# Products with V in pairs of key tiles, and fixed slots for the two feed-forward products

## The chip, the cores and the metric

The kernel runs on one core of a Trainium2 chip as one launch. The metric is the device time of that core in microseconds. Engines are named as in the profile: PE (TensorE), DVE (VectorE), ACT (ScalarE), POOL (GpSimd), SP (SyncE, here the queue of most transfers).

## The reference

`x` has 8 sequences of 512 tokens with 256 features. Two layers each do an attention of `x` to a context of 512 tokens (16 heads of 16 features) and a feed-forward block with 1024 hidden features. The first layer's feed-forward block keeps 4 of 16 blocks of hidden features for each token, chosen by a router, and uses relu; the second uses gelu.

```python
x = x + xattn0(layernorm(x), ctx, ctx, mask)      # q,k,v projections, softmax(q k^T / 4) v, output projection
x = x + ffn0(layernorm(x))                        # h = relu(x w1 + b1) on the top 4 of 16 blocks; y = h w2 + b2
x = x + xattn1(layernorm(x), ctx, ctx)
x = x + ffn1(layernorm(x))                        # h = gelu(x w1 + b1); y = h w2 + b2
```

## The kernel before, in words

A run is one sequence in one layer (16 runs), a group is four heads of a run (4 groups a run, 64 in all). The program is a list of steps t, written out by hand for each engine; a step has eight slots, s = 0 to 7, and every engine goes through the slots in order. In each slot of steps 0 to 65 PE does two kinds of scores: two key scores (L523, 49 rows) of the group of two steps ago, transposed so that ACT's exponential (L721) gives probabilities with keys on the partitions, and two query scores (L508, 48 rows) of this step's group, of which DVE takes the maximum of each row (L841). So a slot has two exponentials and two maxima. A step's maxima are turned by one small matmul in slot 1 of the next step (the max row, L544). A row of the key operand later subtracts them.

Between these, a slot's other work stands in the code's order (function `step`): a first triple of the second product, the max row, transposes of the normalised tokens (L552), projections of queries and keys (L564), router logits (L596), values (L575), output projection (L587), the first product, the other triples, and the product with V. The product with V (`times_v`, L537) multiplies one key tile's probabilities with V for four heads: in the profile eight matmuls of 32 columns. Four key tiles make a group, and ACT takes the result out of its one bank (`take_o`, L754) in slot 2. The first product of the feed-forward block (`first_product`, L622 and L627) makes 128 hidden features for 512 tokens: six matmuls and one that adds the router's penalties. The second product (`second_product`, L640) is done in triples, three matmuls for 128 tokens; a block of a run is eight first products and 32 triples. Between both, ACT applies relu (L773) and POOL splits the result in two halves (L1080, L1082).

With r the run, layer 0's first products stand in steps 12 to 43, four steps a run. The function `place_second` puts the triples: not nearer than three slots behind their first product, not nearer than two slots behind the last triple of the run before, and no more in a slot than its room. In the second layer the feed-forward blocks follow in a tail behind the last group, where this change moves nothing. Counted by t modulo 4: values stand in slot 2 of step 0 and slot 6 of step 1, the output projection in slot 6 of step 0 and slot 2 of step 1, transposes in slots 0 and 4 of step 1, projections in slots 0 and 4 of steps 2 and 3; steps 2 and 3 also hold the transposes (slots 3 and 5) and the router's work (slots 1, 3, 7) of the feed-forward block.

Results of all these matmuls, apart from the two products that accumulate, go to a ring of PSUM banks: five banks while the second product's two are in use (steps 12 to 44), seven otherwise. The program plans the ring ahead (`turn_tables`): each result takes the bank that should be empty first by a table of times in slots, and PE waits until its former content has been taken by ACT (`kdrained`) or DVE (`qdrained`). ACT and DVE take scores first; values, output projections, projections, logits and hidden blocks are taken behind the scores of the slot after. `BANK` and `BEFORE` hold the plan.

Of the kernel before, what the change touches and what calls it, by code (L numbers as in the profile page):

```python
# [29 lines left out]
def need(eng, sem, value, least):  # L30
    if least > 0:
        eng.wait_ge(sem, value)


def merged(nc, ins, out, B, S, D, FF):
# [10 lines left out]
    TB = S // P  # L46
# [5 lines left out]
    NG = RUNS * TB  # L52
# [4 lines left out]
    SM_LAG, MR_LAG, KS_LAG, OE_LAG = 0, 1, 2, 3  # L57
    LOAD, STATS, TURN, PROJ, VAL, OUT = -6, -4, -3, -2, 0, 8
    F_STATS, F_TURN, F_START = 9, 10, 12
    F_SLOTS = (0, 4, 8, 12, 18, 22, 26, 30)  # L60
    T_FIRST = -6
    TAIL = NG + 2
    T_LAST = TAIL + B + 1
# [6 lines left out]
    def run_of(g):  # L70
        return g // TB

    def at_step(t, first):

        r, rest = divmod(t - first, TB)
        return r if rest == 0 and 0 <= r < RUNS else None

    def group_at(t, lag):
        return t - lag if 0 <= t - lag < NG else None

    def ffn_at(t, first, tail_first):

        r, rest = divmod(t - first, TB)
        if rest == 0 and 0 <= r < B:
            return r
        r = t - (TAIL + tail_first) + B
        return r if B <= r < RUNS else None

    def pv_at(t, s):

        if s % 2 == 0:
            return None
        n = 4 * t + (s // 2) - 4 * KS_LAG - 1
        return divmod(n, TB) if 0 <= n < NG * TB else None

    def half_at(t, s, first, slots):

# [8 lines left out]
    def first_slot(r, c):  # L106

        return 8 * (TB * r + F_START) + F_SLOTS[c] if r < B else 8 * (TAIL + r - B) + c

    F_AT = {first_slot(r, c): (r, c) for r in range(RUNS) for c in range(NC)}  # L110

    def place_second():

        placed, u = {}, 0
        for r in range(RUNS):
            for c in range(NC):
                if r < B:
                    u = max(u, first_slot(r, c) + 3)
                if r < B and c == 0 and r > 0:
                    u = max(u, done + 2)  # L120
                for tt in range(TB):
                    if r >= B:
                        u = first_slot(r, c) + 1
                    else:
                        while len(placed.get(u, ())) >= (0 if u % 32 in F_SLOTS else 1 if u % 2 == 0 else 2):
                            u += 1
                    placed.setdefault(u, []).append((r, c, tt))
                    done = u
        return placed
# [91 lines left out]
    with ExitStack() as ctx:  # L221
# [263 lines left out]
        def _(pe):  # L485
# [30 lines left out]
            def key_scores(g, kt, pair, masked):  # L516
                if kt == 0 and pair == 0:
                    pe.wait_ge(mdm[g % 2], 32 * (g // 2 + 1))
                q, k = (stack_at(g // 2, kind) + 2 * (g % 2) + pair for kind in range(2))
                for a in range(2):  # L520
                    rows = slice(64 * a, 64 * a + KROWS)
                    out_ap = bank_of(("e", g, kt, 2 * pair + a))
                    last = pe.matmul(out_ap, stack[rows, k, kt * P:(kt + 1) * P], stack[rows, q, :],  # L523
                                     start=True, stop=not masked)
                    if masked:
                        last = pe.matmul(out_ap, identb[:, :], maskT[:, kt, :], start=False, stop=True)
                    last.then_inc(kfilled, 1)

            def times_v(g, kt):
                n, r = TB * g + kt, run_of(g)  # L530
                pe.wait_ge(kdrained, KD["e", g, kt, G - 1] + 1)
                if kt == 0:
                    need(pe, oev, g, g)
                    if g % TB == 0:
                        pe.wait_ge(qdrained, QD["v", r, 1] + 1)
                for j in range(G):
                    last = pe.matmul(ps_o[32 * j:32 * (j + 1), :], v_sb[:, r % 2, kt * H + (g % TB) * G + j, :],  # L537
                                     probs[:, n % 3, j, :], start=(kt == 0), stop=(kt == TB - 1))
                last.then_inc(pvd, 1)

            def max_rows(g):
                pe.wait_ge(qdrained, QD["s", g, TB - 1, 1, 1] + 1)
                bank = bank_of(("m", g))
                pe.matmul(bank[0:G * TB, 0:P], nmax[:, g % 2, :], identb[:, :], start=True, stop=True).then_inc(kfilled, 1)  # L544
# [101 lines left out]
            def step(t, masked):  # L646
                for s in range(8):
                    g = group_at(t, KS_LAG)
                    if g is not None:
                        key_scores(g, s // 2, s % 2, masked and g < NG // 2)  # L650
                    g = group_at(t, SM_LAG)
                    if g is not None:
                        query_scores(g, s // 2, s % 2, masked and g < NG // 2)
                    seconds = S_AT.get(8 * t + s, [])
                    lead = 1 if t < TAIL else 0
                    for r, c, tt in seconds[:lead]:
                        second_product(r, c, tt)
                    g = group_at(t, MR_LAG)
                    if g is not None and s == 1:
                        max_rows(g)  # L660
                    r = at_step(t, TURN)
                    if r is not None and s in (0, 4):
                        turn("x", "a", r, s // 4)
                    for m in range(2):
                        r = at_step(t, PROJ + m)
                        if r is not None and s in (0, 4):
                            project(r, m, s // 4)
                    r = ffn_at(t, F_TURN, -1)
                    if r is not None and s in (3, 5):
                        turn("y", "f", r, s // 4)  # L670
                    r = ffn_at(t, F_TURN + 1, 0)
                    if r is not None and r < B and s == 1:
                        logits(r)
                    at = half_at(t, s, VAL, V_SLOTS)
                    if at is not None:
                        project_v(*at)
                    at = half_at(t, s, OUT, O_SLOTS)
                    if at is not None:
                        project_o(*at)
                    if r is not None and r < B and s == 3:  # L680
                        turn_logits(r)
                    if r is not None and r < B and s == 7:
                        turn_penalties(r)
                    if 8 * t + s in F_AT:
                        first_product(*F_AT[8 * t + s])
                    for r, c, tt in seconds[lead:]:
                        second_product(r, c, tt)
                    if pv_at(t, s) is not None:
                        times_v(*pv_at(t, s))

            pe.wait_ge(setup_g, G_IDENT)
            for t in range(T_FIRST, PROJ):
                step(t, False)
# [474 lines left out]
```

## Time and profile before

| | us |
|---|---|
| median of 3 runs (lowest, highest) | 1390.28 (1389.57, 1391.27) |
| profiled execution, its span | 1390.4, 1388.3 |
| PE busy | 1296.0 (93%) |
| DVE busy | 846.7 (61%) |
| ACT busy | 787.5 (57%) |
| POOL busy | 592.6 (43%) |

The span is the time from the first to the last instruction of the profiled execution, and the shares are of that span. A matmul's end is modelled, so start to start is the better measure of what one block of matmuls costs PE.

### The profile page before, as it was taken

How to read it: one execution, taken by the hardware profiler on the slowest of the kernel's cores; microseconds unless marked ns; L12 is line 12 of the kernel's file. 1: busy time of each engine (PE TensorE's matmuls, PEld its weight loads, DVE VectorE, ACT ScalarE, POOL GpSimd, SP SyncE). 2: the span in 40 equal slices, each digit the busy share in tenths (PEclk: the TensorE clock that was granted, in tenths of full speed). 3: DMA queues.
4: the chain of work that ended last, by engine and by line, in shares of the span. 5: the costliest groups of instructions: out<-in, count | busy, mean ns of one | idle time of the engine just before them, and what ended most of it. 6: DMA issues, size and time to landing. Idle time of an engine off the chain costs nothing. (4 is left out here: it accounts for less than half of the span.)

```text
span 1388.3 us, 22400 instructions
## 1 busy us (share of the span) xinstructions
PE 1296.0 (93%) x7670; PEld 625.3 (45%) x7670; DVE 846.7 (61%) x1601; ACT 787.5 (57%) x1490; POOL 592.6 (43%) x707
## 2 busy tenths in 40 slices
PE   3799999999999999999999999999999999999998
PEld 1322335444454544445444444323233233888887
DVE  3887866465565655655565565678778784344442
ACT  1277675555545555555555555576767778444443
POOL 6454453635436454454534543334433203543440
PEclk8699999999999999999999999999999999999999
DMA  5454542322413224232141321435435331000000
GB/s 153 95 130 134 136 121 62 88 48 84 101 55 89 44 74 102 64 89 50 63 100 47 90 59 53 100 105 146 125 89 123 107 83 56 26 30 16 31 16 31
DMA packets 107251, 111.62 MB, mean 80 GB/s; under 512 B 19840, under 2 KB 86144, under 8 KB 107136
## 3 DMA queue, kind: packets, MB, share of 16 engines
q1 hardware_dynamic: 95872, 93.11, 26.9%
q10 hardware_dynamic: 11264, 17.05, 3.6%
q8 instruction: 64, 1.05, 0.3%
q14 instruction: 51, 0.42, 0.1%
HBM read 63.21 MB, written 46.66 MB: 79 GB/s over the span
## 5 line engine op out<-in xcount | busy, mean ns | idle before, releaser
L841 DVE TENSOR_REDUCE nmax<-ps 128x1 bf16<-128x512 f32 x1024 | 652.7, 687 | 388.0 <-PE ps L508 386.4
L721 ACT ACTIVATE probs<-ps 128x512 f32<-128x512 f32 x1024 | 551.5, 597 | 430.6 <-PE ps L523 428.9
L537 PE MATMUL ps_o<-probs,v_sb 128*32 128x512 f32 x2048 | 272.9, 604 | 10.1 <-ACT oraw L754 6.4
L640 PE MATMUL ps<-w,hT 128*128 128x256 f32 x1536 | 244.7, 293 | 15.1 <-DVE x_sb L894 6.7
L640 PEld LDWEIGHTS ps<-w,hT 128*128 128x128 f32 x1536 | 201.3, 188 | 94.0 <-issue 71.7
L508 PE MATMUL ps<-stack 48*128 48x512 f16 x1024 | 216.6, 384 | 21.7 <-DMA stack<-img 16.4
L622 PE MATMUL ps<-xnTf,w 128*128 128x512 f32 x768 | 207.9, 406 | 4.5 <-ACT probs L721 3.4
L523 PE MATMUL ps<-stack 49*128 49x512 f16 x1024 | 203.5, 386 | 4.6 <-ACT probs L721 3.8
L523 PEld LDWEIGHTS ps<-stack 49*128 49x128 f16 x1024 | 49.8, 93 | 315.7 <-issue 168.4
L622 PEld LDWEIGHTS ps<-xnTf,w 128*128 128x128 f32 x768 | 134.7, 188 | 50.8 <-issue 17.7
L773 ACT ACTIVATE h<-ps,b 128x512 f32<-128x512 f32 x128 | 88.3, 690 | 97.3 <-PE ps L622 77.0
L886 DVE TENSOR_TENSOR hT<-h,hT 128x512 fp32r<-128x512 f32 x64 | 60.2, 940 | 127.2 <-ACT hT L778 127.2
L1080 POOL CAST hT<-h 128x512 fp32r<-128x512 f32 x64 | 39.0, 609 | 193.2 <-ACT h L773 193.2
L1056 POOL CAST qhl<-q 128x512 f16<-128x512 f32 x64 | 39.0, 610 | 153.9 <-ACT q L748 150.5
L1022 POOL TENSOR_SCALAR rstd<-mv 128x4 f32<-128x4 f32 x32 | 7.7, 242 | 188.5 <-DVE mv L876 188.5
L508 PEld LDWEIGHTS ps<-stack 48*128 48x128 f16 x1024 | 57.1, 95 | 62.2 <-DMA stack<-img 17.2
L1082 POOL TENSOR_TENSOR hT<-h,hT 128x512 fp32r<-128x512 f32 x64 | 81.3, 1270 | 5.2
L1065 POOL TENSOR_TENSOR oT<-num,rbc 128x512 f32<-128x512 f32 x32 | 40.9, 1278 | 94.3 <-DMA num<-oscr 94.3
L1058 POOL TENSOR_TENSOR qhl<-q,qhl 128x512 f16<-128x512 f32 x64 | 74.1, 1158 | 5.1
L1035 POOL TENSOR_SCALAR xn<-x_sb,rstd 128x256 f32<-128x256 f32 x128 | 73.7, 588 | 5.5 <-issue 5.3
L537 PEld LDWEIGHTS ps_o<-probs,v_sb 128*32 128x32 f32 x2048 | 41.1, 108 | 59.4 <-issue 24.1
L575 PE MATMUL ps<-wv,cT 128*128 128x256 f32 x256 | 66.5, 405 | 0.0
(81 smaller groups left out, 1074.5 us busy)
## 6 DMA issues: line engine op xcount, KB each, us to landing
img<-qhl SPq DMA_DIRECT2D x192, 128.0 KB
stack<-img SPq DMA_DIRECT2D x64, 384.0 KB, 5.9
oscr<-oraw ACTq DMA_DIRECT2D x64, 256.0 KB, 3.9
cT<-in_ctx SPq DMA_DIRECT2D x16, 512.0 KB, 3.7
rbc<-rscr SPq DMA_DIRECT2D x32, 256.0 KB
num<-oscr SPq DMA_DIRECT2D x32, 256.0 KB
x_sb<-in_x SPq DMA_DIRECT2D x8, 512.0 KB, 4.7
wraw<-in_L_ffn_w SPq DMA_DIRECT2D x32, 128.0 KB, 3.6
```

Source lines behind the costliest of these rows:

```text
L508: last = pe.matmul(out_ap, stack[rows, q, qt * P:(qt + 1) * P], stack[rows, k, :], start=True, stop=not masked)
L523: last = pe.matmul(out_ap, stack[rows, k, kt * P:(kt + 1) * P], stack[rows, q, :], start=True, stop=not masked)
L537: last = pe.matmul(ps_o[32 * j:32 * (j + 1), :], v_sb[:, r % 2, kt * H + (g % TB) * G + j, :], probs[:, n % 3, j, :], start=(kt == 0), sto ...
L575: last = pe.matmul(bank[:, tt * D:(tt + 1) * D], cT[:, k, at], wv[:, k, :], start=(k == 0), stop=(k == KT - 1))
L622: last = pe.matmul(bank, w1[:, a, k, c * P:(c + 1) * P], xnTf[:, r % 2, b, k, :], start=(m == 0), stop=(r >= B and m == 5))
L640: last = pe.matmul(ps_y[:, tt // 2, tt % 2, :], hT[:, c % 2, a, tt * P:(tt + 1) * P], w2[:, b, c, :], start=(c == 0 and m == 0 and tt % 2 ...
L721: act.activation(probs[:, e % 3, j, :], ps[:, BANK["e", g, kt, j], :], ACT.Exp, scale=1.0 / DH**0.5).then_inc(kdrained, 1)
L773: act.activation(h32[:, :], ps[:, BANK["h", r, c], :], ACT.Relu if r < B else ACT.Gelu, bias=b1[:, layer_of(r), c:c + 1]).then_inc(kdraine ...
L841: dve.tensor_reduce(nmax[:, g % 2, c:c + 1], ps[:, BANK["s", g, qt, pair, a], :], AX_X, ALU.max).then_inc(qdrained, 1)
L1035: pool.tensor_scalar(xn[:, tt, :], x_sb[:, rows_of(r) + tt, :], rstd[:, 2, tt:tt + 1], rstd[:, 1, tt:tt + 1], ALU.add, ALU.mult).then_inc( ...
L1058: pool.tensor_tensor(qhl[:, kind, 1, :], q32[:, :], qhl[:, kind, 0, :], ALU.subtract).then_inc(qlo, 1)
L1082: pool.tensor_tensor(hT[:, c % 2, 1, :], h32[:, :], hT[:, c % 2, 0, :].bitcast(F32), ALU.subtract).then_inc(hlo, 1)
```

## The change

Products with V of two key tiles stand together in slots 1 and 5 (`pv_at` gives a list): key tiles 2 and 3 of the group before in slot 1, and 0 and 1 of the next in slot 5. The first product stands in slots 0 and 4 of all four steps, where it used to stand in slots 2 and 6 of the last two. Triples of the second product may stand in slots 2 and 6 (two) and 3 and 7 (three) alone. Since the ring is planned from the order, its bank numbers change too.

```diff
-    F_SLOTS = (0, 4, 8, 12, 18, 22, 26, 30)
+    F_SLOTS = tuple(range(0, 8 * TB, TB))
+    S_ROOM = (0, 0, 2, 3, 0, 0, 2, 3)
...
     def pv_at(t, s):
-        if s % 2 == 0:
-            return None
-        n = 4 * t + (s // 2) - 4 * KS_LAG - 1
-        return divmod(n, TB) if 0 <= n < NG * TB else None
+        if s not in (1, 5):
+            return ()
+        n = 4 * t + (s // 2) - 4 * KS_LAG - 2
+        return [divmod(n + i, TB) for i in range(2)] if 0 <= n < NG * TB else ()
...
-                        while len(placed.get(u, ())) >= (0 if u % 32 in F_SLOTS else 1 if u % 2 == 0 else 2):
+                        while len(placed.get(u, ())) >= S_ROOM[u % 8]:
                             u += 1
...
-                    if pv_at(t, s) is not None:
-                        times_v(*pv_at(t, s))
+                    for product in pv_at(t, s):
+                        times_v(*product)
```

The built order on PE in a step of the first-product stretch, slots 0 (from its transpose) to 2 of a step 1 (t modulo 4); the names in a row are result and operands. Before:

```order
L552 MATMUL ps<-ident_sb,xn 128x128 x4
L622 MATMUL ps<-xnTf,w 128x512 x6
L627 MATMUL ps<-penT,spread 128x512
L523 MATMUL ps<-stack 128x512 x2
L508 MATMUL ps<-stack 128x512 x2
L640 MATMUL ps<-w,hT 128x256 x3
L544 MATMUL ps<-identb,nmax 16x128
L640 MATMUL ps<-w,hT 128x256 x3
L537 MATMUL ps_o<-probs,v_sb 32x512 x4
L523 MATMUL ps<-stack 128x512 x2
L508 MATMUL ps<-stack 128x512 x2
L640 MATMUL ps<-w,hT 128x256 x3
```

The same slots of the change, whose line numbers are one higher:

```order
L553 MATMUL ps<-ident_sb,xn 128x128 x4
L623 MATMUL ps<-xnTf,w 128x512 x6
L628 MATMUL ps<-penT,spread 128x512
L524 MATMUL ps<-stack 128x512 x2
L509 MATMUL ps<-stack 128x512 x2
L545 MATMUL ps<-identb,nmax 16x128
L538 MATMUL ps_o<-probs,v_sb 32x512 x8
L524 MATMUL ps<-stack 128x512 x2
L509 MATMUL ps<-stack 128x512 x2
L641 MATMUL ps<-w,hT 128x256 x3
L588 MATMUL ps<-wo,oT 128x256 x4
L641 MATMUL ps<-w,hT 128x256 x3
```

The triples around the max row have moved to later slots, and the max row stands right behind the scores, with a pair behind it.

PE in slots 0 to 2 of a step 2, from the projection in slot 0. Before:

```order
L564 MATMUL ps<-xnT,wq 128x512 x2
L523 MATMUL ps<-stack 128x512 x2
L508 MATMUL ps<-stack 128x512 x2
L640 MATMUL ps<-w,hT 128x256 x3
L544 MATMUL ps<-identb,nmax 16x128
L537 MATMUL ps_o<-probs,v_sb 32x512 x4
L523 MATMUL ps<-stack 128x512 x2
L508 MATMUL ps<-stack 128x512 x2
L622 MATMUL ps<-xnTf,w 128x512 x6
L627 MATMUL ps<-penT,spread 128x512
```

And in the change:

```order
L565 MATMUL ps<-xnT,wq 128x512 x2
L623 MATMUL ps<-xnTf,w 128x512 x6
L628 MATMUL ps<-penT,spread 128x512
L524 MATMUL ps<-stack 128x512 x2
L509 MATMUL ps<-stack 128x512 x2
L545 MATMUL ps<-identb,nmax 16x128
L538 MATMUL ps_o<-probs,v_sb 32x512 x8
L524 MATMUL ps<-stack 128x512 x2
L509 MATMUL ps<-stack 128x512 x2
L641 MATMUL ps<-w,hT 128x256 x3
```

The first product has moved from slot 2 to slot 0, behind the projection; ACT then takes two results of slot 0 behind the exponentials of slot 1.

PE in an attention-only stretch, from the transpose in slot 4 of a step 1 to the projection in slot 0 of the step after. Before:

```order
L552 MATMUL ps<-ident_sb,xn 128x128 x4
L523 MATMUL ps<-stack 128x512 x2
L508 MATMUL ps<-stack 128x512 x2
L537 MATMUL ps_o<-probs,v_sb 32x512 x4
L523 MATMUL ps<-stack 128x512 x2
L508 MATMUL ps<-stack 128x512 x2
L575 MATMUL ps<-wv,cT 128x256 x4
L523 MATMUL ps<-stack 128x512 x2
L508 MATMUL ps<-stack 128x512 x2
L537 MATMUL ps_o<-probs,v_sb 32x512 x4
L523 MATMUL ps<-stack 128x512 x2
L508 MATMUL ps<-stack 128x512 x2
```

And in the change:

```order
L553 MATMUL ps<-ident_sb,xn 128x128 x4
L524 MATMUL ps<-stack 128x512 x2
L509 MATMUL ps<-stack 128x512 x2
L538 MATMUL ps_o<-probs,v_sb 32x512 x8
L524 MATMUL ps<-stack 128x512 x2
L509 MATMUL ps<-stack 128x512 x2
L576 MATMUL ps<-wv,cT 128x256 x4
L524 MATMUL ps<-stack 128x512 x2
L509 MATMUL ps<-stack 128x512 x2
L524 MATMUL ps<-stack 128x512 x2
L509 MATMUL ps<-stack 128x512 x2
L565 MATMUL ps<-xnT,wq 128x512 x2
```

The product with V of slot 7 has moved away from between the scores and stands in a pair, in slot 5 or in slot 1 of the next step.

## Rows read from the trace of the kernel before

**Rows 1.** The page's engines: busy us, share of the span, instructions.

```profile
PE 1296.0 (93%) x7670; PEld 625.3 (45%) x7670; DVE 846.7 (61%) x1601; ACT 787.5 (57%) x1490; POOL 592.6 (43%) x707
```

**Rows 2.** Busy time by stretch: first-product stretch, attention-only steps.

```profile
core 0: us, PE busy (x) PEld busy (x) DVE busy (x) ACT busy (x) POOL busy (x), PEclk, DMA share, GB/s
632.00:718.00 86.00, 84.15 (x491) 39.83 (x491) 49.79 (x104) 47.00 (x91) 40.05 (x46) 1.00 0.28 69
987.00:1043.00 56.00, 52.37 (x321) 16.39 (x316) 44.58 (x79) 39.64 (x79) 21.91 (x30) 1.00 0.46 115
```

**Rows 3.** Timeline of PE, first-product stretch: start, us, instruction, [idle before].

```profile
650.33 0.66 PE L552 MATMUL ps<-ident_sb,xn 128*128 128x128 f32 x4
650.87 1.67 PE L622 MATMUL ps<-xnTf,w 128*128 128x512 f32 x6
652.38 0.39 PE L627 MATMUL ps<-penT,spread 128*128 128x512 bf16 x1
652.70 0.39 PE L523 MATMUL ps<-stack 49*128 49x512 f16 x2
652.92 0.38 PE L508 MATMUL ps<-stack 48*128 48x512 f16 x2
653.24 0.62 PE L640 MATMUL ps<-w,hT 128*128 128x256 f32 x3
653.86 0.22 PE L544 MATMUL ps<-identb,nmax 128*16 128x128 bf16 x1
654.01 0.61 PE L640 MATMUL ps<-w,hT 128*128 128x256 f32 x3
654.55 1.06 PE L537 MATMUL ps_o<-probs,v_sb 128*32 128x512 f32 x8
655.55 0.39 PE L523 MATMUL ps<-stack 49*128 49x512 f16 x2
...
658.90 0.97 PE L640 MATMUL ps<-w,hT 128*128 128x256 f32 x6
659.80 1.07 PE L537 MATMUL ps_o<-probs,v_sb 128*32 128x512 f32 x8
```

**Rows 4.** Timeline of PE four steps later: the same max row.

```profile
739.84 0.22 PE L544 MATMUL ps<-identb,nmax 128*16 128x128 bf16 x1
```

**Rows 5.** Timeline of PE: a slot in which a transpose waits.

```profile
678.40 0.39 PE L523 MATMUL ps<-stack 49*128 49x512 f16 x2
...
679.57 0.63 PE L552 MATMUL ps<-ident_sb,xn 128*128 128x128 f32 x4 [0.56 <-ACT probs L721]
```

**Rows 6.** Timeline of ACT in the same slot.

```profile
678.82 1.09 ACT L721 ACTIVATE probs<-ps 128x512 f32<-128x512 f32 x2 [0.79 <-PE ps L523]
679.79 0.69 ACT L773 ACTIVATE h<-ps,b 128x512 f32<-128x512 f32 x1
```

**Rows 7.** Timeline of DVE in an attention-only step: two maxima, the values.

```profile
1024.67 1.29 DVE L841 TENSOR_REDUCE nmax<-ps 128x1 bf16<-128x512 f32 x2 [1.17 <-PE ps L508]
1025.87 0.68 DVE L848 TENSOR_TENSOR v_sb<-ps,bv_b 128x512 f32<-128x512 f32 x1
```

**Rows 8.** Timeline of PE in attention-only steps, a period from 991.57 on.

```profile
991.57 1.98 PE L564 MATMUL ps<-cT,wk 128*128 128x512 f32 x4
...
1012.22 0.63 PE L552 MATMUL ps<-ident_sb,xn 128*128 128x128 f32 x4 [0.53 <-DVE x_sb L857]
...
1019.47 0.63 PE L552 MATMUL ps<-ident_sb,xn 128*128 128x128 f32 x4 [0.53 <-DVE x_sb L857]
1020.03 0.39 PE L523 MATMUL ps<-stack 49*128 49x512 f16 x2
...
1022.10 1.99 PE L575 MATMUL ps<-wv,cT 128*128 128x256 f32 x8
1024.03 0.39 PE L523 MATMUL ps<-stack 49*128 49x512 f16 x2
...
1026.70 1.96 PE L564 MATMUL ps<-xnT,wq 128*128 128x512 f32 x4 [0.53 <-ACT probs L721]
...
1047.48 1.98 PE L564 MATMUL ps<-cT,wk 128*128 128x512 f32 x4
```

## The prediction

> **What bounds the kernel now.** I read the page's table of engines first: PE is busy 93% of the span and no other engine over 61% [rows 1]. Then the busy time by stretch, since the kernel has two kinds of four-step period [rows 2]. In the first-product stretch (steps 12 to 43, five banks) PE is busy 84.15 of 86.0 us and DVE and ACT little over half: PE's own chain of matmuls sets the time. In the attention-only steps (before 12 and from 45 on, seven banks) PE is busy 52.4 of 56.0 us, but DVE 44.6 and ACT 39.6, so PE also waits for banks that they empty. Then PE's timeline of both. The reader should see in it that in the first-product stretch one block starts where the one ahead ends, with work of the feed-forward between the scores and every product with V [rows 3]. The same max row comes again 85.98 us later, at 739.84 [rows 4]: that is the period.
>
> The profiled execution took 1390.4 us, its span 1388.3, the median of the runs shown is 1390.28; the sum is made against 1390.4.
>
> **What PE saves in a first-product period.** PE works in three tilings: scores (48 or 49 rows), full-array work, products with V (32 columns). Query scores follow key scores after 0.22 us, without a change; the next block follows the query scores after 0.32 us [rows 3]. A change so costs about 0.1 us. Counted in the order, 32 slots hold 80 changes before and 64 after, because eight pairs stand in place of sixteen single products: 1.6 us. The second product in triples costs 0.54 us for three matmuls ahead of a product with V and 0.90 for six [rows 3], 0.12 a matmul; the 0.18 over three of them is the change and about 0.1 for the first weights, which nothing covers. Entries into full-array work fall from 32 to 25: 0.7 us. The max row in the middle of two triples makes them last 1.31 us instead of 0.90; that goes in two of four steps: 0.8 us. The second key tile of a pair has no row; beyond the saved change I take 0.05 us, halfway between 0 and 0.1, eight times: 0.4 us. PE's idle 1.9 us of a period may all go. Sum of the gains: 5.4 us a period.
>
> The Trainium skill, page TensorEngine Tiling (Array Packing), section Tiling Modes, says that a change of tiling mode drains TensorE. The trace agrees with 0.1 us a change; by that rule alone this change could only gain, and the time would be the first rival's below.
>
> **What takes the place of the idle time.** Before, a slot of the first-product stretch held two of these blocks beside its scores or one large one (2.85 us from 652.70 to 655.55 [rows 3]). Now the work is lumped: scores with a first product (and a projection, which used to have slots of its own), scores with a pair, scores with one or two triples, scores with three. A slot always asks four banks for its scores, and a bank comes free at a time counted from the slot's start:
> - From the key scores to a transpose that takes the first exponential's bank: 1.17 us [rows 5].
> - ACT's next instruction after the two exponentials starts 0.97 us after them, and ends 2.08 us after the key scores [rows 5, 6]. I take 2.2 for a projection's or the logits' bank.
> - Two maxima take 1.20 us to the next start and the addition of V's bias 0.68 [rows 7]. The key scores of that slot start at 1024.03 and the block that needs V's bank at 1026.70, so 2.67 us, and for a score block, which needs no fresh weights, 2.6 [rows 7, 8]. The output projection is emptied by the same chain.
>
> Walking the new order with these, the bank names taken from the program's ring planner, for the 32 slots:
> 1. The max row, in slot 1, used to stand behind a triple. Now it stands right behind the scores, at 0.54, and needs a bank of the same slot: 1.17 in two steps, 0.63 late. With a projection and a first product in slot 0, two of five banks are still held, and it waits for a maximum (0.9 late); in the step with the logits these wait for the projection's bank (2.2 instead of 0.86, 1.3 late). Sum 3.5 us. Behind it on PE stand the pair and everything else.
> 2. In slot 5 of the two steps with projections the last query scores wait for the slot's first exponential, 0.85 late: 1.7 us.
> 3. The bank of V or of the output projection (slots 2 and 6) is next needed by query scores in slot 4 or 0. Slot 3 or 7 with three triples lasts about 1.8 us (0.54 of scores, 0.54 and 6 times 0.12), so these scores would start at 2.0, and wait until 2.6: 0.6 late, three times. Once the slot is empty of triples, because a block's first triple may not stand nearer than two slots behind the last one of the block before: the first product then starts 2.9 us after slot 3 instead of 1.0, 1.9 late. Sum 3.7 us; before, this wait is in the idle 1.9.
> 4. The logits' bank in slot 3 (0.8), short slots with one triple ahead of slots 3 and 7 (0.15, four times) and DVE's queue behind the last addition of the block (0.3): 1.7 us.
>
> New waits 10.6 us, gains 5.4: 5.2 us a period longer, and 8 periods: **42 us**.
>
> **The attention-only steps.** From a projection at 991.57 to the same one at 1047.48 a period is 55.9 us [rows 8]. Transpose to transpose takes 7.25 us (1012.22 to 1019.47), and from there to the projection 7.23 [rows 8]. In the second, the product with V in slot 7 lies inside DVE's 2.67 us and costs nothing; the one in slot 5 costs its own time. After the change slot 5 holds both: transpose 0.56, scores and pair 2.44 (0.54 and 1.9), scores and V 2.47 (1022.10 to 1024.03 is 1.93 of it), then the same 2.67: 8.1 us, 0.9 longer, in both stretches. The four slots between a step's pair and the next (6, 7, 0, 1, scores alone where step 0 has neither transpose nor projection) hold 8 maxima at 0.60 us: the max row can start only 3.8 us after slot 6, while the scores alone need 1.9, and a matching lump follows slot 3. From 991.57 to the transpose at 1012.22, 20.65 us, I get 22.6: 2.0 longer. The three stretches to 1047.48, 20.8 us, grow by 0.8 since four score slots' banks are asked at once. Sum 4.6 us a period. There are four full such periods late, and the early and last steps, with fewer projections, count as 2.6: **30 us**. The tail is not moved.
>
> The Trainium skill, page TensorEngine Tiling (Array Packing), section Performance Considerations, says that tiling speeds TensorE but not the emptying of PSUM, which can become the limit. The trace agrees: DVE's two maxima of a slot take 1.29 us [rows 7] where the four score matmuls need 0.54 us. The rule speaks against bunching score slots, and the sum above already holds what that costs.
>
> **Sum.** 1390.4 + 42 + 30 = 1462 us.
>
> **Unknowns.** The pair: its second tile may cost what a single one does (nothing saved beyond the change) or 0.1 less; over 128 pairs at most 6 us either way. The walk's waits: the least is what rows show directly, the max row's 0.63 in each step and 0.6 behind V and the output projection four times, 4.9 us a period, which the gains would cancel: then the first-product stretch stays as it is, and 1390.4 + 30 is 1420 us. The most adds the chain through POOL of the third rival.
>
> **Rivals.**
> - *Faster: the changes of tiling decide.* If the ring hides the waits (banks come free before the lumps need them), 5.4 us a period remain, 43 us, and in the attention-only steps four changes fewer in 33 steps, 13 us, which gives 1334 us. For it speaks that PE's own chain binds now. Against it stands the transpose's wait of 1.17 us for an exponential of its own slot [rows 5], which the new order makes regular. It decides below 5.4 us of new waits a period and with none in the other steps. With half the gain about 1362 us. Chance 0.08.
> - *A small loss:* half the walk's waits, with the attention-only loss, 1390 to 1424 us: 0.10.
> - *Larger loss through POOL.* With projection and first product in one slot, ACT takes the projection ahead of the hidden block and POOL both at once; the walk has the hidden block ready just ahead of its triple. If it comes 1 us late in four slots a period, 32 us: 1494 us. Against it: POOL is busy 43% [rows 1]. Chance 0.10.
> - *No effect* would need gains and waits to cancel in both stretches: 0.02.
>
> **How the numbers follow.** Forecast (1424 to 1485 us) 0.70. The range over all, 1420 to 1496, leaves out the faster rival, most of the no-effect case and part of the small loss. A change under 0.2% can't be told from none here: faster 0.08, same 0.02, slower 0.90.
>
> **What would show it.** Right: the period between max rows in the first-product stretch grows from 86.0 to about 91 us; the max row stands about 1.2 us behind its key scores, with idle time ahead of it put down to an exponential; pairs last 1.9 us; PE's idle share grows while its busy time falls; DVE's additions end the waits in slots 4 and 0; the attention-only period grows to about 60.5 us. Wrong: periods at or below 86 and 56 us, or waits on POOL's halves ahead of the second product.

## The result, and the profile after

The changed kernel takes 1501.24 us (median of 4 runs, 1499.19 to 1506.69) against 1390.42 (4 runs, 1389.57 to 1391.27): a ratio of 1.0803, 95% interval 1.0773 to 1.0834. The profiled execution took 1499.2 us, 108.8 more than the one before; the forecast was 1462 with a range to 1496.

The page of the kernel after: busy time of the engines, and the clock granted to TensorE in 40 slices, in tenths of full speed.

```profile
PE 1347.9 (90%) x7670; PEld 666.8 (45%) x7670; DVE 847.9 (57%) x1601; ACT 786.6 (53%) x1490; POOL 591.0 (39%) x707
PEclk8699999999999999999999999998999999999999
```

Against [rows 1], DVE, ACT and POOL are busy as long as before. PE is busy 52 us longer with the same instructions, and that is the surprise: an order with fewer changes of tiling should not lengthen its busy time. The mean granted clock is 0.960 of full speed, before 0.988. The slices hardly show it; the steps do. A step or period in which the granted clock lies below 1.00 is said here to hold a fall.

Busy time and granted clock of the kernel after by stretch, cut at max rows: first three long stretches (up to the first-product stretch, that stretch, the attention-only steps behind it), then steps of the first-product stretch, then six attention-only steps.

```profile
core 0: us, PE busy (x) PEld busy (x) DVE busy (x) ACT busy (x) POOL busy (x), PEclk, DMA share, GB/s
51.90:224.43 172.53, 156.34 (x811) 52.12 (x810) 122.05 (x229) 102.43 (x206) 77.45 (x101) 0.91 0.42 109
224.43:947.45 723.02, 671.87 (x3889) 332.95 (x3889) 394.22 (x799) 375.25 (x717) 319.01 (x364) 0.99 0.27 69
947.45:1264.38 316.93, 283.22 (x1555) 93.80 (x1556) 220.00 (x383) 191.72 (x383) 81.57 (x106) 0.93 0.36 92
...
590.25:611.86 21.61, 19.38 (x117) 9.98 (x118) 13.78 (x28) 11.01 (x22) 7.35 (x11) 1.00 0.35 75
...
657.73:680.55 22.82, 20.93 (x122) 9.54 (x123) 12.08 (x33) 12.26 (x25) 10.74 (x10) 1.00 0.43 105
680.55:703.34 22.79, 20.56 (x117) 10.54 (x118) 13.89 (x28) 11.02 (x22) 7.34 (x11) 0.93 0.25 48
...
1065.25:1078.26 13.01, 11.87 (x72) 3.35 (x71) 9.76 (x17) 10.41 (x22) 6.06 (x9) 1.00 0.65 152
1078.26:1093.80 15.54, 13.34 (x86) 5.38 (x86) 13.16 (x27) 8.92 (x19) 8.75 (x17) 1.00 0.62 131
1093.80:1112.95 19.15, 16.77 (x91) 6.27 (x89) 11.59 (x19) 9.77 (x21) 3.57 (x2) 0.91 0.23 71
1112.95:1127.13 14.18, 13.61 (x76) 3.96 (x74) 9.95 (x16) 10.13 (x21) 3.53 (x4) 1.00 0.23 74
...
1141.80:1158.99 17.19, 14.99 (x86) 5.49 (x86) 13.17 (x27) 8.93 (x19) 5.99 (x8) 0.90 0.35 77
...
1178.09:1193.91 15.82, 15.25 (x75) 4.27 (x74) 9.95 (x16) 10.12 (x21) 3.53 (x4) 0.89 0.21 66
```

The same attention-only steps of the kernel before (those that begin at 1065.25 to 1112.95 after):

```profile
986.80:998.91 12.11, 11.45 (x71) 2.73 (x70) 9.87 (x17) 9.94 (x21) 5.61 (x8) 1.00 0.62 160
998.91:1013.31 14.40, 13.09 (x85) 4.93 (x85) 12.97 (x27) 9.58 (x20) 7.19 (x13) 1.00 0.72 152
1013.31:1029.13 15.82, 14.76 (x92) 5.53 (x90) 11.59 (x19) 9.95 (x21) 5.57 (x6) 1.00 0.29 86
1029.13:1042.70 13.57, 12.97 (x75) 3.20 (x73) 10.06 (x16) 10.07 (x21) 3.54 (x4) 1.00 0.23 70
```

Two things are to be seen. The three attention-only steps at full clock are longer than before by 0.6 to 1.1 us: these are the waits that the prediction walked. And the same step comes out longer again where the clock is below 1.00, with the same instructions: 14.18 us at 1.00 and 15.82 at 0.89, or 15.54 and 17.19. What is lacking of the clock (0.11 of 15.82 us is 1.74) is nearly what is lost (1.64). In the first-product stretch less is lost: 22.79 us at 0.93 against 21.61, which is 1.18 where 1.60 is lacking. Summed over all steps (length times one minus the clock), it is 16.2 us up to 224.43, 9.7 in the first-product stretch and 22.4 behind it; before, 4.5, 0 and 0. So at most 43.8 of the 108.8 us go with the clock.

PE's timeline after, in the first-product stretch and then in attention-only steps, the first at full clock and the next with a fall: start, us, instruction, [idle before].

```profile
607.37 0.39 PE L524 MATMUL ps<-stack 49*128 49x512 f16 x2
608.16 0.39 PE L509 MATMUL ps<-stack 48*128 48x512 f16 x2 [0.40 <-DVE x_sb L858]
608.48 0.66 PE L553 MATMUL ps<-ident_sb,xn 128*128 128x128 f32 x4
...
656.24 0.39 PE L524 MATMUL ps<-stack 49*128 49x512 f16 x2
...
657.32 0.39 PE L509 MATMUL ps<-stack 48*128 48x512 f16 x1 [0.47 <-ACT probs L722]
657.73 0.22 PE L545 MATMUL ps<-identb,nmax 128*16 128x128 bf16 x1
658.47 1.54 PE L597 MATMUL ps<-xnTf,rw 128*16 128x512 f32 x6 [0.53 <-ACT q L749]
659.94 1.92 PE L538 MATMUL ps_o<-probs,v_sb 128*32 128x512 f32 x16
661.80 0.39 PE L524 MATMUL ps<-stack 49*128 49x512 f16 x2
...
679.38 0.39 PE L524 MATMUL ps<-stack 49*128 49x512 f16 x2
680.55 0.22 PE L545 MATMUL ps<-identb,nmax 128*16 128x128 bf16 x1 [0.56 <-ACT probs L722]
...
685.23 0.39 PE L524 MATMUL ps<-stack 49*128 49x512 f16 x2
...
686.31 0.70 PE L524 MATMUL ps<-stack 49*128 49x512 f16 x2 [0.47 <-ACT probs L722]
687.82 0.39 PE L509 MATMUL ps<-stack 48*128 48x512 f16 x2 [0.81 <-ACT probs L722]
688.14 2.73 PE L623 MATMUL ps<-xnTf,w 128*128 128x512 f32 x6
...
1092.70 0.63 PE L553 MATMUL ps<-ident_sb,xn 128*128 128x128 f32 x4 [0.90 <-DVE x_sb L858]
1093.26 0.39 PE L524 MATMUL ps<-stack 49*128 49x512 f16 x2
1093.49 0.38 PE L509 MATMUL ps<-stack 48*128 48x512 f16 x2
...
1100.81 0.63 PE L553 MATMUL ps<-ident_sb,xn 128*128 128x128 f32 x4 [0.89 <-DVE x_sb L858]
1101.37 0.61 PE L524 MATMUL ps<-stack 49*128 49x512 f16 x2
...
1102.33 3.13 PE L538 MATMUL ps_o<-probs,v_sb 128*32 128x512 f32 x16
1105.39 0.39 PE L524 MATMUL ps<-stack 49*128 49x512 f16 x2
...
1110.53 1.96 PE L565 MATMUL ps<-xnT,wq 128*128 128x512 f32 x4 [0.90 <-DVE v_sb L849]
```

The max row at 680.55 stands 1.17 us behind its key scores (679.38) with 0.56 us of idle ahead of it, where [rows 3] had a triple there; the first product at 688.14 stands 2.91 behind the key scores of the slot ahead. The pair lasts 1.86 us from 659.94 to 661.80, and 3.06 from 1102.33 to 1105.39: the second for the most part at the lower of the clock's two levels, 1.2 GHz. The matmuls at that level follow the transpose that waited 0.89 us; the transpose at 1092.70 had waited 0.90 us, and the matmuls behind it ran at full clock.

What PE's query scores (line 509) waited for in the first-product stretch after: releaser, us in total, times. Before, the same matmuls waited 0.2 us there in all.

```profile
  ACT probs L722: 20.7, 39
  DVE x_sb L858: 6.4, 16
  DVE v_sb L849: 4.4, 9
```

The longest of the list are for the banks of the walk: an exponential's of the same slot, the output projection's (`x_sb`), V's (`v_sb`).

### The profile page after: what moved, and what is told of

Read it like the earlier page. It is cut to its first block and busy times, and to the rows that moved or that the text cites. A ratio compares the mean times of both kernels' runs of the same rounds, so it can differ in the third digit from the quotient of the medians.

```text
span 1497.1 us, 22400 instructions
## 1 busy us (share of the span) xinstructions
PE 1347.9 (90%) x7670; PEld 666.8 (45%) x7670; DVE 847.9 (57%) x1601; ACT 786.6 (53%) x1490; POOL 591.0 (39%) x707
## 5 line engine op out<-in xcount | busy, mean ns | idle before, releaser
L722 ACT ACTIVATE probs<-ps 128x512 f32<-128x512 f32 x1024 | 546.0, 600 | 527.9 <-PE ps L524 527.7
L509 PE MATMUL ps<-stack 48*128 48x512 f16 x1024 | 248.9, 393 | 69.5 <-ACT probs L722 34.3
L538 PE MATMUL ps_o<-probs,v_sb 128*32 128x512 f32 x2048 | 266.5, 640 | 0.0
L641 PE MATMUL ps<-w,hT 128*128 128x256 f32 x1536 | 236.9, 293 | 10.8 <-DVE hT L887 6.2
L524 PE MATMUL ps<-stack 49*128 49x512 f16 x1024 | 213.8, 392 | 14.6 <-DVE v_sb L849 5.6
L623 PE MATMUL ps<-xnTf,w 128*128 128x512 f32 x768 | 221.5, 425 | 1.6 <-POOL xnTf L1074 1.6
L623 PEld LDWEIGHTS ps<-xnTf,w 128*128 128x128 f32 x768 | 139.5, 191 | 47.1 <-issue 21.2
L509 PEld LDWEIGHTS ps<-stack 48*128 48x128 f16 x1024 | 64.2, 95 | 168.4 <-ACT probs L722 73.7
L538 PEld LDWEIGHTS ps_o<-probs,v_sb 128*32 128x32 f32 x2048 | 56.7, 114 | 116.4 <-issue 100.5
L565 PE MATMUL ps<-xnT,wq 128*128 128x512 f32 x128 | 66.6, 644 | 6.8 <-DVE v_sb L849 5.4
```

What stands on the lines that cost most here:

```text
L509: last = pe.matmul(out_ap, stack[rows, q, qt * P:(qt + 1) * P], stack[rows, k, :], start=True, stop=not masked)
L623: last = pe.matmul(bank, w1[:, a, k, c * P:(c + 1) * P], xnTf[:, r % 2, b, k, :], start=(m == 0), stop=(r >= B and m == 5))
L641: last = pe.matmul(ps_y[:, tt // 2, tt % 2, :], hT[:, c % 2, a, tt * P:(tt + 1) * P], w2[:, b, c, :], start=(c == 0 and m == 0 and tt % 2 ...
L722: act.activation(probs[:, e % 3, j, :], ps[:, BANK["e", g, kt, j], :], ACT.Exp, scale=1.0 / DH**0.5).then_inc(kdrained, 1)
```

## Experiments

The theory, from this trace: the walked bank waits of both stretches are there, and the rest is the clock, which falls where PE waits longer than before. The rival: all of it is waits, of which the walk missed a third, and the lower clock is only seen beside them. Times are of one execution; where there were more, their spread is given. Runs of before on the same chips gave 1389.5 to 1392.3 us.

**The two stretches apart.** Pairs only outside steps 12 to 43, the rest as before:

```diff
+        def pairs(t):
+            return not 12 <= t < 44
+
         n = 4 * t + (s // 2) - 4 * KS_LAG - 1
-        return divmod(n, TB) if 0 <= n < NG * TB else None
+        if pairs(t):
+            at = () if s not in (1, 5) else (n - 1, n) if s == 5 or pairs(t - 1) else (n,)
+        else:
+            at = () if s % 2 == 0 else (n - 1, n) if s == 1 and pairs(t - 1) else (n,)
+        return [divmod(i, TB) for i in at if 0 <= i < NG * TB]
...
```

> The kernel before with pairs of products with V in the attention-only steps alone (steps before 12 and from 44 on); first and second products and the products with V of steps 12 to 43 as before. Theory: two costs add up there, the waits for banks that the prediction walked (30 us) and stretches in which PE's granted clock falls to 1.2 GHz, which the prediction left out. The trace of the change lost 9% of the clock in 173 us and 7% in 334 us of these steps, about 39 us of matmul time, against some 5 us before. So about 1390 + 30 + 30 = 1450 us (1440 to 1460), with the granted clock below 0.97. Rival one, the waits alone: 1420 us and a clock as before (0.988). Rival two, the missing time comes from the first-product stretch: below 1420 us.

1460.35 us, 70.3 more than the 1390.04 of before beside it. The first-product stretch lasts what it did (periods of 86.0 us), the late attention-only periods mostly 65.2 instead of 55.9. That is 10 over the middle of what the theory expected and far above the walk alone.

The complement: the change's code with `pairs(t)` true in steps 12 to 43 alone.

> The complement: the new order in steps 12 to 43 alone (pairs, first product in slots 0 and 4, triples in 2, 3, 6, 7), single products with V in odd slots elsewhere. Theory: the walk's 5.2 us a period hold here (the changed trace has 91.5 us a period where the walk has 91.2), so 42 us, and about 5 us for the few clock falls of that stretch: 1437 us (1430 to 1445), and the sum of this loss and that of the kernel with pairs in the attention-only steps alone is the whole loss of 111 us within 6 us. Rival (the first-product stretch holds the missing 39 us): 1470 us.

1430.63 us, 40.6 more, and its attention-only steps are those of before to the hundredth (55.9). 70.3 and 40.6 are 110.9, the whole loss: the stretches add up. The max row waits for an exponential 8.9 us in 16 of the 32 steps, 0.56 us each time (walked: 0.63 in two of four steps); the query scores wait 21.6 us for exponentials over the whole run, nearly the 20.7 above.

**Does filling PE's waits bring the clock back?** Slots 0 and 4 of attention-only steps compute their query scores three more times, over themselves; the result is the same.

```diff
+                outs = {}
+                if not masked and not NARROW[0] <= g < NARROW[1] and pair == 0 and qt % 2 == 0:
+                    outs = {a: bank_of(("s", g, qt, pair, a)) for a in range(2)}
+                    for _ in range(3):
+                        for a in range(2):
+                            rows = slice(64 * a, 64 * a + QROWS)
+                            pe.matmul(outs[a], stack[rows, q, ...], stack[rows, k, :], start=True, stop=True)
...
```

> The changed kernel with PE kept at work where it waits: in slots 0 and 4 of the attention-only steps the two query scores are computed three times more into their own banks ahead of the ones that count (0.65 us of extra matmuls a slot, two slots a step, some 33 steps: 43 us of added PE work). The output is the same. Theory: PE's idle time in these steps lets the granted clock fall; with the waits filled the clock stays at 2.4 GHz, the falls (some 25 us net of those that hit waits anyway) go, and most of the added matmuls lie in waits: 1465 to 1490 us, faster than the changed kernel although it computes more, and granted clock above 0.975. Rival: the clock's falls cost nothing since PE waits anyway, and the waits are longer than walked: 1505 to 1545 us.

1500.07 us at a clock of 0.973: the clock came back in part, the time did not. Two of the four steps pay for the extra matmuls (14.17 to 15.45 and 13.02 to 13.95 us at full clock), and that ate the gain. Inconclusive. The same fill in the kernel before:

> The control: the same extra query scores in the kernel before, whose clock hardly falls. Both theories: nothing to gain; 0.65 us in two slots of 33 steps is 43 us if nothing hides it, and about half lies in waits of 0.5 to 0.6 us for banks: 1395 to 1425 us, clock 0.985 or more. If it were faster than 1388 us, repeated matmuls would help by something other than the clock.

1416.92 us, 27 more, clock 0.986: in the order of before, some 43 us of extra work cost 27 and gave nothing back. The better test fills only slots whose next block waits for the bank of V or of the output projection anyway:

```diff
-                if not masked and not NARROW[0] <= g < NARROW[1] and pair == 0 and qt % 2 == 0:
+                if not masked and not NARROW[0] <= g < NARROW[1] and (g % TB, 2 * qt + pair) in ((0, 4), (1, 0), (1, 4), (2, 0)):
```

> The changed kernel with the extra query scores (three more times, 0.65 us) only in the slots of the attention-only steps that wait for the bank of V or of the output projection (slot 4 of steps 0 and 1, slot 0 of steps 1 and 2, by t modulo 4), where the trace of the kernel with all the fills shows step times equal to those of the changed kernel's steps without a clock fall (15.55 against 15.54 us). Theory (clock): the added work is free there, and of 89 us at 1.2 GHz between the first and the last max row the some 43 us that lie in these steps go; at 0.48 us for each us of low clock that is 20 us: 1480 us (1472 to 1488), with granted clock 0.97 or more. Rival (the falls cost nothing): 1500 us or more.

1488.38 us (1486.06 and 1490.70), 1.0703 of before (1.0655 to 1.075): with more matmuls it is 13 us faster than the changed kernel, whose lowest run was 1499.19, though the median lies just above the 1488 that the theory allowed. Windows of this kernel: a whole attention-only period, then steps that answer to 1093.80 and 1141.80 above.

```profile
1006.29:1066.57 60.28, 55.40 (x341) 19.57 (x342) 44.72 (x79) 39.22 (x80) 24.68 (x35) 1.00 0.48 117
1083.75:1101.28 17.53, 15.91 (x104) 6.48 (x102) 11.82 (x20) 9.74 (x21) 3.72 (x3) 1.00 0.25 78
1128.45:1145.67 17.22, 15.69 (x97) 6.05 (x98) 13.21 (x27) 8.94 (x19) 6.39 (x9) 0.90 0.43 90
```

The step that took 19.15 us at 0.91 takes 17.53 at 1.00 with 13 more recorded matmuls; the other step still holds a fall (17.22 at 0.90), which lies at its start, ahead of its filled slot. A period without any fall lasts 60.28 us. This decides against the rival, for the part that these slots hold: nothing that empties a bank was changed, work was added, and the time went down with the clock's falls. Between the first and the last max row this kernel is 17 us shorter than the changed one, and 21 us less of the clock is lacking; the rest of the run is 4 us longer, for which no cause is shown.

**Moving one triple ahead of the max row**, to fill the wait for its bank in the changed kernel:

```diff
-    S_ROOM = (0, 0, 2, 3, 0, 0, 2, 3)
+    S_ROOM = (0, 1, 2, 2, 0, 1, 2, 2)
```

> The changed kernel with room for one triple in slots 1 and 5, two in the others that may hold any (0, 1, 2, 2, 0, 1, 2, 2): a triple stands between the scores and the max row again. Theory (the max row and the last query scores wait for banks of their own slot): the triple fits in the waits of slot 1 in all steps and of slot 5 in two, so 0.36 to 0.54 us a slot leave slots 2, 3, 6 and 7, some 2.5 us a period, against more tile changes (about 0.8 us) and a longer wait for V's bank in shorter slots (0.36 us three times): 1 us a period less, 1485 to 1500 us. Rival (the max row does not matter): more tile changes alone, 1505 to 1515 us.

1516.06 us, a miss: slower, and a bit beyond what the rival allowed. Of the waits of the query scores over the whole run, those for the output projection grew from 6.4 to 12.1 us and those for V from 5.2 to 8.3 (engine, line waited for, us in total, times, longest):

```profile
PE ps L509 <- ACT probs L722: 33.9, 82, 0.8
...
PE ps L509 <- DVE x_sb L858: 12.1, 16, 0.8
...
PE ps L509 <- DVE v_sb L849: 8.3, 10, 0.8
```

The query scores' waits for exponentials stayed (34.3 us in the changed kernel). The max row's own wait for an exponential did go, from 8.7 us to 0.4, but these two waits for DVE's additions grew by as much, 8.8 us: the thinner slots 3 and 7 expose them. So the wait was moved and not removed. First-product periods without and with a fall last 91.45 and 92.63 us (90.30 and 91.49 in the changed kernel).

**Half of the change alone.** The new slots of the feed-forward with single products with V (`pairs(t)` false everywhere):

> The change's slots for first products (0 and 4) and triples (2, 3, 6, 7), with single products with V in slots 1, 3, 5 and 7 as before. Attention-only steps as before, so no clock falls there. Theory (the prediction's walk of the first-product stretch): the max row right behind the scores and the last query scores of slot 5 still wait for banks of their own slot (5.2 us a period), the wait for V's bank is covered by the product with V in slots 3 and 7, and the saved changes of the pairs are missing: about 2 to 3 us a period longer, 1405 to 1415 us. Rival (the pairs make the whole loss of that stretch): 1390 us or less.

1434.46 us, a miss: I expected this half to carry less. Its first-product period is 90.56 us, as long as with the pairs. The max row waits just as much, and the second product now waits for halves that POOL makes:

```profile
PE ps L514 <- ACT probs L727: 20.6, 41, 0.7
...
PE ps L550 <- ACT probs L727: 8.9, 16, 0.6
PE ps L646 <- POOL hT L1088: 7.3, 24, 0.5
```

That wait is the third rival's, and it is small: 7.3 us, where before lost 2.2 and the whole change none ahead of its triples. The other half, pairs with the old slots:

> Pairs of products with V in all steps, with the slots of first products and triples as before. In the attention-only steps this is the kernel with pairs there alone (1460 us, 70 above the kernel before). In the first-product stretch a triple stands ahead of the max row and projections and first products stand apart, so the walk's waits for banks of the same slot stay small; but slots 3 and 7 lose their product with V and wait for V's bank: theory 0 us, plus or minus 1.5 us a period: 1450 to 1475 us. Rival (pairs lose in the first-product stretch as much as the whole change): 1500 us.

1496.89 us, nearer to the rival's 1500 than to the theory. The first-product period is 89.0 us here, the attention-only periods 65.2. So in the first-product stretch the losses don't add: the pairs alone cost 3.0 us a period, the slots alone 4.6, both 4.3. The traces show different waits there. With the slots alone the query scores wait 19.7 us for exponentials, and V's and the output projection's banks are not among their waits; with the pairs alone they wait 20.4 us for those two banks and 4.8 for exponentials. That each half lumps the scores' neighbours by itself is how I read this; no run shows it apart.

**Removing a wait at its source.** Both kernels wait for banks of V and the output projection because DVE takes two maxima first. Here DVE takes these results ahead of the maxima of the slot after, and the planner counts them as empty at 1.3 slots instead of 1.7:

```diff
...
                 for s in range(8):
-                    g = group_at(t, SM_LAG)
-                    if g is not None:
-                        for a in range(2):
-                            maxima(g, s // 2, s % 2, a)
                     at = half_at(t, s - 1, VAL, V_SLOTS)
                     if at is not None:
                         values(*at)
...
+                    g = group_at(t, SM_LAG)
+                    if g is not None:
+                        for a in range(2):
+                            maxima(g, s // 2, s % 2, a)
```

In the kernel before:

> The kernel before, with DVE taking values and output projections ahead of the two maxima of the slot after instead of behind them (and the ring planned for it). DVE sits idle ahead of these maxima (1.17 us in the rows), so the maxima start at most 0.2 us later, and the bank comes free about 1.5 us earlier. Theory (what waits behind slots 3 and 7 is V's and the output projection's bank, 2.67 us after the scores): the waits of 0.53 us ahead of transposes and projections in the attention-only steps and the 0.28 and 0.44 of score blocks go, some 1.5 to 2 us a period, 10 to 14 us in all: 1376 to 1382 us. Rival (another wait ends there at once, as the exponentials' banks): 1386 to 1391 us.

1375.99 us (1375.18 and 1376.79), 0.9894 of before (0.9866 to 0.9923). Its timeline on PE: the transpose at 1007.81 follows the scores ahead without idle time.

```profile
1007.28 0.39 PE L525 MATMUL ps<-stack 49*128 49x512 f16 x2
1007.50 0.38 PE L510 MATMUL ps<-stack 48*128 48x512 f16 x2
1007.81 0.66 PE L554 MATMUL ps<-ident_sb,xn 128*128 128x128 f32 x4
```

The attention-only period is 53.75 us instead of 55.9, and the transposes' 5.3 us of waits for the output projection's bank are gone. DVE's order and the ring's plan changed together; no run tells their shares apart. In the changed kernel:

> The same early additions in the changed kernel. Theory: item 3 of the prediction's walk (0.6 three times and 1.5 us once a period, 8 periods) and the 2.67 us behind slots 3 and 7 of the attention-only steps (0.9 us three times and 0.8 once a period, 6.6 periods) go for the greater part, 40 to 45 us, and with shorter idle times some of the clock falls, 10 to 20 us: 1440 to 1455 us. Rival (the additions are not what is waited for): above 1485 us.

1440.61 us, 60 less than the changed kernel, clock 0.976 instead of 0.960. The first-product period is mostly 88.81 us; the late periods are 57.9 to 58.5 instead of 61.9 to 66.8. Its timeline on PE where the changed kernel has 685.23 to 688.14:

```profile
661.68 0.39 PE L526 MATMUL ps<-stack 49*128 49x512 f16 x2
...
662.54 0.61 PE L526 MATMUL ps<-stack 49*128 49x512 f16 x2 [0.25 <-DVE v_sb L851]
663.14 0.50 PE L511 MATMUL ps<-stack 48*128 48x512 f16 x2
```

The last query scores start 1.46 us behind the key scores, where it was 2.59 (687.82). The bank waited for there was V's: the plan of the changed kernel (`BEFORE`) gives it to the first of these scores, and DVE's addition (L849) starts at 687.08 and takes 0.68 us; the profile puts the wait down to an exponential, whose bank the second takes. The time came out as expected, its parts did not: the lacking clock went from 48.3 to 20.7 us, at most 28 where I expected 10 to 20, and the other 33 of the 60 us are fewer than the 40 to 45 expected of the waits. Shorter waits and fewer falls came together here, so this run alone would not tell them apart; with the fill of waiting slots (1488.38 us) it fits.

Last, the first of these two with ACT taking the finished products with V (`take_o`) ahead of the exponentials of slot 2 instead of behind, since PE waited 6.4 us for that:

```diff
                 for s in range(8):
+                    g = group_at(t, OE_LAG)
+                    if g is not None and s == 2:
+                        take_o(g)
                     g = group_at(t, KS_LAG)
...
                     g = group_at(t, OE_LAG)
-                    if g is not None and s == 2:
-                        take_o(g)
```

> The kernel before with DVE's early additions, and with ACT taking the result of the products with V ahead of the two exponentials of slot 2 instead of behind them, since the next product with V waited for it (6.4 us in all, 0.64 a time, in the trace of before). The result is there when slot 2 starts, so the exponentials start some 0.3 us later at most. Theory: of the 1376 us of the early additions alone another 3 to 7 us go: 1369 to 1373 us. Rival (the later exponentials cost as much, or the wait is for the exponentials of the same product anyway): 1374 to 1380 us.

1373.50 us (4 runs, 1372.96 to 1375.28), 0.9885 of before (0.9868 to 0.9901): the fastest of all. The wait for `oraw` is down to 0.3 us, but only some 2 of its 6.4 us came back, less than expected, and the runs of the two kernels just touch (1375.18 and 1375.28). In the first-product stretch a period grew from 85.70 to 85.88 us, and first products waited 4.7 us for exponentials there instead of 3.4; over the whole run the query scores' waits for exponentials grew from 0.2 to 6.8 us. That these are the exponentials which start later fits, but no run shows it apart.

## Why the prediction came out short

- **Direction and places of the waits: right.** The max row waits for an exponential of its own slot (1.17 us behind the key scores, walked from [rows 5]), the logits for the projection's bank (656.24 to 658.47 us, 2.23; walked 2.2 from [rows 6]), the first product stands 2.91 us behind slot 3's scores (walked 2.9), the query scores ahead of it start 2.59 us behind the same key scores (walked 2.6 from [rows 7, 8]; the profile puts this one down to an exponential, but the bank was V's, as the run with DVE's early additions shows). The reason given for 2.6, that a score block needs no fresh weights, does not fit the page of before, which lists a weight load for each score matmul (L508 PEld x1024). Wrong was that PE's busy time would fall: it grew by 52 us.
- **First-product stretch, term 42 us: measured 42.9, and that is luck.** A period without a fall is 90.30 us, 4.3 longer than 85.98, not 5.2. Over the stretch 33 to 35 us are the order itself and 8 to 10 the clock, which the term did not hold. The new waits were walked well: from start to start in the period 590.25 to 680.55 and against the walk's own baselines, its four items are 3.6, 1.8, 3.7 and 1.9 us (walked 3.5, 1.7, 3.7 and 1.7), 11.0 in all. Only, where the max row was to wait for a maximum, the query scores ahead of it wait for an exponential (0.47 us at 635.20, as at 657.32). The mis-sized term is the gains: 11.0 less 4.3 leaves about 6.7 us, where the sum had 5.4. In the rows, blocks other than scores cost 4.8 us less a period (pairs 1.1, triples 1.5, the rest mostly projections, first products, values and output projections), where the sum had 3.5 beside the idle time. Its count of 64 changes leaves out the max row, which in three of four steps now stands alone between scores and a pair; with it there are 67.
- **Attention-only steps, term 30 us: this is the step that failed.** Its waits were right: a period without falls is 60.28 us in the kernel with the fill, walked 60.5, and the 66 us by which everything outside the first-product stretch grew hold some 32 us besides the clock. What the term left out is the clock: 34.1 us more of it went missing there (16.2 and 22.4 after, 4.5 before). The walk priced a wait of 0.9 us at 0.9 us. It counted no work at full clock that would run at 1.2 GHz behind it, since the rows of before show the clock at 1.00 [rows 2] and the walk took that as given.
- **Sum.** 33 us of the order in the first-product stretch, 32 elsewhere, 44 of clock: 109 us, with the clock taken at its most. Without the clock the forecast of 1462 would have been 7 us too high; with it the kernel lies 5 us beyond the range, whose upper end I had hung on a chain through POOL that did not come (only the half with the feed-forward's slots alone shows more of its wait, 7.3 us).
- **The rivals.** That changes of tiling decide is refuted by every run with the new order; the halves show that neither alone gains.

The Trainium skill, page TensorE: Matmul & The Clock Gate, section A second HAM failure mode: psum-queue depth-cycling, tells of a kernel that cycles through PSUM banks, idles a little between groups of matmuls, and swings between the two levels of the clock. The trace agrees: waits of 0.25 to 0.9 us for banks, and attention-only steps at granted clocks of 0.85 to 0.98 among others at 1.00. By that rule the change, which lengthens just these gaps, costs more than their length.

**What stays open.** Why a step falls in one period and not in the next with the same waits (15.54 us at 1078.26, 17.19 at 1141.80) is not shown by these runs. Nor is it shown whether the waits let the clock fall or the slots with scores alone that now stand in a row ahead of some falls: the step at 1141.80 begins slow, and between 1135.53 and its start PE has only waits under 0.5 us. The fill, which adds score matmuls where PE waits, speaks for the waits in its own slots. Of the 44 us only the 13 of the fill kernel were taken back without a bank coming free earlier; the rest is worked out from the clock and the lengths of the steps.

## What to carry to other kernels

Before lumping work on an engine, walk each bank or buffer from the start of its slot to its release: the walk here gave the periods without a fall to within 1%, though the time added in a first-product period only as 5.2 us for 4.3. Then look at what the waits do to the clock: a wait on TensorE can cost its own length and, behind it, part of the rate of the matmuls that follow, so a range has to hold a case in which the granted clock falls. And where a wait has an owner, as DVE's two maxima ahead of an addition of 0.7 us [rows 7], look at that engine's order first: serving the results that hold a bank ahead of the scores gave 1.1% where reordering PE lost 8%.

## What the runs showed of the hardware that was not expected

- The granted clock fell in attention-only steps in which no wait for a bank was longer than 0.9 us (1093.80 at 0.91, 1141.80 at 0.90); a pair of products with V then took 3.06 us instead of 1.86.
- Repeating matmuls made a kernel faster: 1488.38 us against 1501.24, with steps at 17.53 us instead of 19.15.
- In an attention-only step the loss follows the lacking clock almost one to one (1.64 us for 1.74), although PE waits for other engines there; in a first-product step it was 1.18 us for 1.60.
